# Layer-norm statistics aggregated on GpSimd from their halves, four buffers, activations one group later

## The chip, the cores and the metric

One Trainium2 chip, one core of it. The metric is the time of the whole kernel on the device in microseconds (us), as the median of several runs. Engines: TensorE (PE in the rows; PEld is its weight load), VectorE (DVE), ScalarE (ACT), GpSimd (POOL) and SyncE (SP, which here only issues DMAs). A trailing q (SPq) marks an engine's queue.

## The reference, cut to what matters

A graph network on 50000 nodes of 128 features with 100000 edges, sorted by their destination:

```python
def _layernorm(x, axis=-1, eps=1e-05):
    m = jnp.mean(x, axis=axis, keepdims=True)
    v = jnp.var(x, axis=axis, keepdims=True)
    return (x - m) / jnp.sqrt(v + eps)
...
h = jnp.maximum(_layernorm(x, axis=-1), 0.0)
x = x + _L0_gnn_ref(h, edge_index, ...)
h = jnp.maximum(_layernorm(x, axis=-1), 0.0)
x = x + _L1_gnn_ref(h, edge_index, ...)
```

The change touches only the first line that calls `_layernorm`: h = relu(layernorm(x)) for all nodes.

## The kernel before, in words

The program has a first part and four phases (three SAGE layers, phases 1 to 3, and the attention, phase C). The phases work on 196 tiles of 256 nodes; GpSimd gathers the rows of neighbours from a table in HBM, TensorE sums them by masks that VectorE makes. The table of phase 1 is `tab[0]`, which the first part writes: it holds relu(layernorm(x)).

The first part runs over 49 groups (`NSG`) of 1024 nodes, 8 nodes a partition (`GJ`). A group's input lies in one of 7 buffers (`GR`) of `x_g` and is normalised in place:

- SP (`sync_program`): `load_g(0..5)` are issued ahead; then for each group g it waits for `h_a` (normalised), issues the store to `tab[0]` (L443), waits for the store that freed the buffer of group g + 6, and issues the load of group g + 6 (L411).
- VectorE (`stats_g`, `scale_g`, L1013 to L1033): eight `bn_stats` (L1018) give six numbers per node: for the even and the odd half of its 128 features the count, the mean and the count times the variance. Eight `bn_aggr` (L1023) make mean and variance of them, `mv`, in two buffers. `scale_g` makes 1/std (L1030) and -mean/std (L1032). In the order of `groups(a, b)`, `scale_g(g - 1)` follows `stats_g(g)`.
- ScalarE (`scalar_program`): Sqrt of group g (L649), then the eight Relu activations of group g - 1 (L656), with scale 1/std and bias -mean/std.

Among the calls of `groups` VectorE also prepares the edges: it finds each tile's run of edges, packs each edge in a word, compacts the words in eight moves (`close_up`, L1112 and L1113: a mask of the words to move, and a predicated copy), and later makes the index lists from them (L1137 to L1147, L1155, L1156). These steps are spread by hand: between two moves stands one group (12 to 18), after the moves come the groups 19 to 24, then the index work, then the rest.

GpSimd serves that preparation: it gathers rows of `dst` (L565), the runs (L575), then waits for the end of the moves (`net_v`), stores the words to `packed` (L582), waits until that has landed, and gathers seven windows of it (L588). After that it waits for the branch flag `flag_rdy` and begins with the gathers of phase 1 (L621), which also wait for all stores of `tab[0]`.

After its last `scale_g` VectorE raises `flag_rdy`, works out each tile's degrees (L1201 to L1210, nine more moves), and makes the first masks (L1221), which the sums of phase 1 (L838) need.

Of the kernel before, what the change touches and what calls it, by code (L numbers as in the profile page):

```python
# [7 lines left out]
ALU = mybir.AluOpType  # L8
# [3 lines left out]
P = 128  # L12
N = 50000
E = 100000
D = 128
# [14 lines left out]
GTAIL = N - (NSG - 1) * SG * TILE  # L30
GR = 7
GAHEAD = 5
MOVES = 8
MOVES_S = 9
HALF = NG // 2
# [122 lines left out]
def build(nc, x, src, dst, wl1, bl1, wr1, wlh, blh, wrh, w_gat, att_s, att_d, bias, out):  # L158
# [11 lines left out]
    with ctx:  # L170
        def sb(name, shape, dt=F32):
            return ctx.enter_context(nc.sbuf_tensor(name, shape, dt))
# [112 lines left out]
        g_c = sage[:, 6912:7968].rearrange("p (r j c) -> p r j c", r=RING, j=2)  # L285
        xin = sb("xin", [P, RING, 2, D])
        mask = sb("mask", [P, MRING, TILE])
        bst = sb("bst", [P, GJ, 6])
        mv = sb("mv", [P, 2, GJ, 2])
        std = sb("std", [P, 2, GJ])  # L290
        rstd = sb("rstd", [P, 2, GJ])
        nmr = sb("nmr", [P, 2, GJ])
        own_c = own_w[:, :].rearrange("p (r j c) -> p r j c", r=DEEP, j=2)
        cut = cut_w[:, :].bitcast(BF16).rearrange("p (w n) -> p w n", w=WRING)
        prob = sage[:, 0:4608].rearrange("p (w n) -> p w n", w=MRING)
# [58 lines left out]
        def pair(bk, w=D, stride=D):  # L354
# [7 lines left out]
                 "st3 x1_v x1b_v stx0 stx1 "  # L362
                 "one_v turn cl0 cl1 cl2 cl3 cl4 cl5 cl6 cl7 cl8 cl9 cl10 cl11 cx0 cx1 cx2 cx3 cx4 cx5 cut_v sc_a zm_done "
                 "mx_v mt_a fs_v pf_a br_done hs_v pr_a t1_v "
                 "pv_done res_v cd_v bn_v out0 out1 out2 out3 zrow flag_v flag_ps wg_cp flag_rdy "
                 "ge_v ge_a ge_m gn_v gn_a "
                 "gn_m low_g edge_st prep_seq turn_v turn_s chain_v chain_ps shift_g").split()
        S = {n: sem(n) for n in names}
# [165 lines left out]
        def gpsimd_program(eng):  # L534
            g = S["const_g"]
            eng.memset(ident[:, :], 0.0).then_inc(g, 1)
            eng.iota(iota_i[:, :], pattern=[[1, RUN]], base=0, channel_multiplier=0).then_inc(g, 1)
            eng.iota(part_i[:, :], pattern=[[P, 2]], base=0, channel_multiplier=1).then_inc(g, 1)
            eng.wait_ge(g, 1)
            eng.affine_select(out=ident[:, :], in_=ident[:, :], compare_op=ALU.not_equal, fill=1.0,  # L540
                              base=0, pattern=[[-1, P]], channel_multiplier=1).then_inc(g, 1)
            eng.memset(shift_m[:, :], 0.0).then_inc(S["shift_g"], 1)
            eng.wait_ge(S["shift_g"], 1)
            eng.affine_select(out=shift_m[:, :], in_=shift_m[:, :], compare_op=ALU.not_equal, fill=1.0,
                              base=1, pattern=[[-1, HALF]], channel_multiplier=1).then_inc(S["shift_g"], 1)
            eng.memset(rows[:, :, :], 0.0).then_inc(S["zrow"], 1)
            eng.memset(low[:, :], 0.0).then_inc(S["low_g"], 1)
            eng.memset(g_row[:, :], 0.0).then_inc(S["low_g"], 1)
            eng.memset(g_dst[:, :], 0.0).then_inc(S["low_g"], 1)
            eng.memset(g_sum[:, :], 0.0).then_inc(S["low_g"], 1)  # L550
            eng.memset(g_new[:, :], 0.0).then_inc(S["low_g"], 1)
            eng.memset(g_node[:, :], 0.0).then_inc(S["low_g"], 1)
            eng.memset(g_x[:, :], 0.0).then_inc(S["low_g"], 1)
            eng.memset(g_init[:, :, :], 0.0).then_inc(S["low_g"], 1)
            eng.wait_ge(S["low_g"], 8)

            eng.affine_select(out=low[:, :], in_=low[:, :], compare_op=ALU.is_ge, fill=1.0,
                              base=0, pattern=[[1, P]], channel_multiplier=-1).then_inc(S["low_g"], 1)
            eng.memset(g_init[:, 1, D + 1:D + 2], -BIG).then_inc(S["low_g"], 1)
            eng.memset(g_node[:, D:D + 1], 1.0).then_inc(S["low_g"], 1)  # L560


            eng.wait_ge(S["prep_v"], 1)
            for q in range(2):
                eng.indirect_dma_start(out=row_d[:, q, :], out_offset=None,  # L565
                                       in_=dst.rearrange("(p a) -> p a", a=NAT),
                                       in_offset=bass.IndirectOffsetOnAxis(ap=row_i[:, q:q + 1], axis=0)
                                       ).then_inc(S["row_ld"], 16)

            eng.wait_ge(S["prep_v"], 2)  # L570
            eng.wait_ge(S["edge_st"], 64)
            view = [a.rearrange("(p a) -> p a", a=RUN + 1) for a in edges]
            for q in range(2):
                for a, to in zip(view, (run_s, run_d)):
                    eng.indirect_dma_start(out=to[:, q, :], out_offset=None, in_=a,  # L575
                                           in_offset=bass.IndirectOffsetOnAxis(ap=start_i[:, q:q + 1], axis=1)
                                           ).then_inc(S["run_ld"], 16)


            eng.wait_ge(S["net_v"], 1)  # L580
            eng.wait_ge(S["front_d"], 32)
            eng.dma_start(packed[FRONT:FRONT + NG * RUN].rearrange("(u e) -> u e", u=HALF),  # L582
                          word[:, :, :].rearrange("u q e -> u (q e)")).then_inc(S["pk_st"], 16)
            eng.wait_ge(S["pk_st"], 16)
            blocks = packed.rearrange("(p a) -> p a", a=P)
            to = [head[:, k, :] for k in range(4)] + [tail[:, 0, :], tail[:, 1, :], head[:, 4, :]]
            for k in range(7):
                eng.indirect_dma_start(out=to[k], out_offset=None, in_=blocks,  # L588
                                       in_offset=bass.IndirectOffsetOnAxis(ap=slice_i[:, k:k + 1], axis=1)
                                       ).then_inc(S["win_ld"], 16)  # L590
            eng.wait_ge(S["flag_rdy"], 1)
            ok = eng.value_load(flag[0:1, 0:1], min_val=0, max_val=1)
            with eng.If(ok):
                fast_gpsimd(eng)
            with eng.Else():
                general_gpsimd(eng)
# [34 lines left out]
        def scalar_program(eng):  # L631
# [9 lines left out]
                eng.wait_ge(S["wt_ps"], 8)  # L641
                eng.activation(wg[:, D:D + 2], bank[0][:, 0:2], ACT.Copy).then_inc(S["wg_cp"], 1)

            for g in range(NSG + 1):
                if g == GAHEAD:
                    weights()
                if g < NSG:
                    eng.wait_ge(S["ln_v"], g + 1)
                    eng.activation(std[:, g % 2, :], mv[:, g % 2, :, 1], ACT.Sqrt, bias=eps[:, 0:1]  # L649
                                   ).then_inc(S["ln_a"], 1)  # L650
                o = g - 1
                if o >= 0:

                    eng.wait_ge(S["nmr_v"], o + 1)
                    for j in range(GJ):
                        a = eng.activation(x_g[:, o % GR, j * D:(j + 1) * D], x_g[:, o % GR, j * D:(j + 1) * D],  # L656
                                           ACT.Relu, bias=nmr[:, o % 2, j:j + 1], scale=rstd[:, o % 2, j:j + 1])
                    a.then_inc(S["h_a"], 1)

            eng.wait_ge(S["flag_rdy"], 1)  # L660
# [310 lines left out]
        def vector_program(eng):  # L971
# [41 lines left out]
            def stats_g(g):  # L1013

                eng.wait_ge(S[f"xg{g % GR}"], 16 * (g // GR + 1))
                wait(eng, S["ln_v"], g)
                for j in range(GJ):
                    m = eng.bn_stats(bst[:, j, :], x_g[:, g % GR, j * D:(j + 1) * D])  # L1018
                m.then_inc(S["bn_v"], 1)
                wait(eng, S["ln_a"], g - 1)  # L1020
                eng.wait_ge(S["bn_v"], g + 1)
                for j in range(GJ):
                    m = eng.bn_aggr(mv[:, g % 2, j, :], bst[:, j, :])  # L1023
                m.then_inc(S["ln_v"], 1)

            def scale_g(g):

                eng.wait_ge(S["ln_a"], g + 1)
                wait(eng, S["h_a"], g - 1)
                eng.reciprocal(rstd[:, g % 2, :], std[:, g % 2, :]).then_inc(S["rs_v"], 1)  # L1030
                eng.wait_ge(S["rs_v"], g + 1)
                eng.scalar_tensor_tensor(nmr[:, g % 2, :], mv[:, g % 2, :, 0], -1.0, rstd[:, g % 2, :], ALU.mult,  # L1032
                                         ALU.mult).then_inc(S["nmr_v"], 1)  # L1033

            def groups(a, b):

                for g in range(a, b):
                    stats_g(g)
                    if g:
                        scale_g(g - 1)  # L1040
            groups(0, 1)


# [114 lines left out]


            groups(29, NSG)  # L1160
            scale_g(NSG - 1)
            eng.sem_inc(S["flag_rdy"], 1)
            ok = eng.value_load(flag[0:1, 0:1], min_val=0, max_val=1)
# [6 lines left out]
        def fast_vector(eng, op, close_up):  # L1170
            eng.wait_ge(S["low_g"], 11)

            def stats(g, k, tile, at):

                wait(eng, S["ln_v"], k)
                for j in range(2):
                    m = eng.bn_stats(bst[:, j, :], tile[:, at, j, :])
                m.then_inc(S["bn_v"], 1)

            def stats_end(g, k):  # L1180

                eng.wait_ge(S["bn_v"], k + 1)
                if g.i is not None:
                    eng.sem_inc(S["turn_v"], 1)
                for j in range(2):
                    m = eng.bn_aggr(mv[:, g.b, j, :], bst[:, j, :])
                m.then_inc(S["ln_v"], 1)

            def scale(g, k):
# [601 lines left out]
```

## Time and profile before

| what | us |
|---|---|
| three runs, median (lowest to highest) | 3117.99 (3116.34 to 3125.95) |
| the profiled execution, its time | 3122.33 |
| the profiled execution, its span from the first to the last instruction | 3120.2 |
| VectorE busy | 1977.0 (63%) |
| ScalarE busy | 1408.4 (45%) |
| GpSimd busy | 1834.2 (59%) |
| TensorE matmul busy | 2053.8 (66%) |

A row of the timeline gives the start in us, the busy time, the engine, the line of the kernel, the operation with out<-in, the shapes and the count of like instructions merged in the row; in brackets stands how long the engine was idle before it and what ended that. Busy times of merged instructions overlap a little, so the difference of two starts is the better price. GpSimd's spans are rough.

### The profile page before, as it was taken

To read this page: it belongs to the slowest core of one execution; us is meant where nothing else is said; L and a number is where in the kernel's file an instruction comes from. 1 tells how busy PE (TensorE), PEld (TensorE's weight loads), DVE (VectorE), ACT (ScalarE), POOL (GpSimd) and SP (SyncE) were. 2 spreads that over 40 slices of the span, in tenths; PEclk is the share of its full clock that TensorE was granted. 3 is DMA by queue.
4 is the path that set the end of the run, shared out by engine and by line. 5 is a ranking of instruction groups with operands and counts; after the bars stand their busy time and mean duration, and the time that the engine had idled before them with its cause. 6 is when DMAs were issued, how large, how long until landed. Compare 5 with 4: busy or idle time off the path is not lost. (4 is left out here: it accounts for less than half of the span.)

```text
span 3120.2 us, 51333 instructions
## 1 busy us (share of the span) xinstructions
PE 2053.8 (66%) x12372; PEld 1776.5 (57%) x12372; DVE 1977.0 (63%) x8287; ACT 1408.4 (45%) x3735; POOL 1834.2 (59%) x1800
## 2 busy tenths in 40 slices
PE   0004777877774767676766888898885565555555
PEld 0003666766664665565655777777774454555554
DVE  8975444444452444444454888888885777777777
ACT  4791333333330222222222555555555666666665
POOL 1007666666647766666646666666663566666664
PEclk9998889889896898888887999999997778778778
DMA  6774666666664666666664777777775455655555
GB/s 216 241 278 109 191 192 191 194 189 192 194 198 113 195 199 188 192 198 184 203 199 122 219 217 222 221 219 222 221 219 148 125 150 148 151 144 150 147 150 134
DMA packets 600968, 576.10 MB, mean 185 GB/s; under 512 B 83395, under 2 KB 561301, under 8 KB 600640
## 3 DMA queue, kind: packets, MB, share of 16 engines
q1 hardware_dynamic: 402272, 337.58, 36.8%
q0 software_dynamic: 57280, 105.90, 15.6%
q10 hardware_dynamic: 141120, 129.32, 12.1%
q8 instruction: 107, 1.75, 0.2%
q14 instruction: 189, 1.55, 0.2%
HBM read 378.74 MB, written 207.75 MB: 188 GB/s over the span
## 5 line engine op out<-in xcount | busy, mean ns | idle before, releaser
L621 POOL DMA_INDIRECT rows<-tab,idx x1323 | 1370.2, 1036 | 832.2 <-issue 355.4
L838 PE MATMUL bank<-mask,rows 128*128 128x128 f32 (+1 forms) x3528 | 695.8, 338 | 169.2 <-issue 123.2
L1241 DVE TENSOR_TENSOR sage<-bank,sage 128x256 f32<-128x256 f32 x588 | 248.4, 422 | 837.8 <-remote 526.1
L838 PEld LDWEIGHTS bank<-mask,rows 128*128 128x128 f32 x3528 | 596.7, 212 | 233.6 <-issue 169.7
L621 POOL DMA_INDIRECT rows<-tab_c,idx x441 | 444.2, 1007 | 320.6 <-issue 124.6
L709 ACT ACTIVATE sage<-bank,b_col 128x256 f32<-128x256 f32 x392 | 185.2, 473 | 818.1 <-remote 498.7
L1221 DVE TENSOR_SCALAR mask<-iota,dcol 128x256 f32<-128x256 f32 (+1 forms) x1323 | 410.0, 343 | 0.1
L939 PE MATMUL bank<-ident,mask 128*128 128x128 f32 x784 | 164.9, 347 | 295.9 <-issue 208.1
L863 PE MATMUL bank<-sage,wcat 128*128 128x256 f32 x784 | 266.5, 425 | 51.6 <-issue 43.3
L872 PE MATMUL bank<-ident,sage 128*128 128x128 f32 x784 | 173.2, 306 | 188.2 <-issue 103.4
L939 PEld LDWEIGHTS bank<-ident,mask 128*128 128x128 f32 x784 | 109.9, 175 | 323.7 <-issue 225.7
L872 PEld LDWEIGHTS bank<-ident,sage 128*128 128x128 f32 x784 | 148.7, 202 | 247.1 <-issue 218.7
L769 ACT ACTIVATE mask<-cut_w,rows 128x256 f32<-128x256 bf16 (+1 forms) x441 | 186.2, 475 | 190.8 <-issue 176.4
L949 PE MATMUL bank<-rows,sage 128*128 128x131 f32 x1568 | 267.2, 327 | 1.9 <-ACT sage L789 1.9
L864 PE MATMUL bank<-sage,wcat 128*128 128x256 f32 x784 | 259.6, 414 | 1.8 <-issue 1.8
L949 PEld LDWEIGHTS bank<-rows,sage 128*128 128x128 f32 x1568 | 250.5, 241 | 2.2 <-ACT sage L789 2.2
L1252 DVE SCALAR_TENSOR_TENSOR sage<-sage 128x256 f32<-128x256 f32 x588 | 246.5, 419 | 4.8 <-ACT sage L709 4.8
L1247 DVE TENSOR_TENSOR sage<-sage 128x256 f32<-128x256 f32 x588 | 246.8, 420 | 1.6 <-DMA sage<-inv_d 1.3
L1423 DVE TENSOR_REDUCE mx<-bank 128x2 f32<-128x512 f32 x196 | 134.6, 687 | 140.4 <-remote 82.5
L678 ACT ACTIVATE sage<-sage,nmr,rstd 128x128 f32<-128x128 f32 x392 | 172.3, 487 | 48.0 <-issue 27.5
L903 PE MATMUL bank<-wcat,sage 128*128 128x128 f32 x784 | 184.3, 317 | 4.1 <-issue 4.0
L716 ACT ACTIVATE sage<-bank 128x256 f32<-128x256 f32 x392 | 149.1, 380 | 82.7 <-remote 53.9
(210 smaller groups left out, 3406.3 us busy)
## 6 DMA issues: line engine op xcount, KB each, us to landing
sage<-inv_d SPq DMA_DIRECT2D x588, 128.0 KB
turned<-sage ACTq DMA_DIRECT2D x392, 128.0 KB
tab<-sage ACTq DMA_DIRECT2D x392, 128.0 KB
sage<-turned SPq DMA_DIRECT2D x392, 128.0 KB
tab_c<-sage ACTq DMA_DIRECT2D x196, 132.0 KB
own_w<-tab_c SPq DMA_DIRECT2D x196, 132.0 KB
tab<-sage SPq DMA_DIRECT2D x49, 512.0 KB, 3.5
xin<-tab SPq DMA_DIRECT2D x196, 128.0 KB
```

The source lines that it names most:

```text
L621: eng.indirect_dma_start(out=rows[:, s.win[w], 0:width], out_offset=None, in_=table, in_offset=bass.IndirectOffsetOnAxis(ap=idx[:, s.w + w ...
L769: m = eng.activation(score[:, s.sw + w, a:b], cut[:, s.win[w], a:b], ACT.Identity, bias=rows[:, s.win[w], D:D + 1])
L838: m = eng.matmul(to[:, a:b], rows[:, s.win[w], 0:D], mask[:, s.mw[w], c:c + b - a], start=(w == 1), stop=(w == 2))
L863: eng.matmul(to, wcat[:, ph - 1, D:2 * D], own_t[:, o.v, :], start=True, stop=False)
L864: eng.matmul(to, wcat[:, ph - 1, 0:D], agg_t[:, o.r, :], start=False, stop=True).then_inc(S["dense_done"], 1)
L872: m = eng.transpose(ps_n[o.b][:, j * P:(j + 1) * P], new_t[:, o.v, :].rearrange("p (n j) -> p j n", j=2)[:, j, :], ident[:, :])
L939: m = eng.transpose(ps_z[s.t % 3][:, j * TILE + n * P:j * TILE + (n + 1) * P], score[:, s.sw + j + n, (1 - n) * P:(2 - n) * P], ident[:, :])
L949: m = eng.matmul(ps_o[o.k][:, j * TILE:j * TILE + D + 3], prob[:, o.sw + j + n, (1 - n) * P:(2 - n) * P], rows[:, o.win[j + n], 0:D + 3], ...
L1221: m = eng.tensor_scalar(to[:, g.mw[w], a:b], io[:, a:b], node, None, ALU.is_equal)
L1241: eng.tensor_tensor(agg_t[:, o.r, :], ps[:, 0:TILE], own_t[:, o.v, :], ALU.add).then_inc(S["sum_v"], 1)
L1247: eng.tensor_tensor(agg_t[:, o.r, :], agg_t[:, o.r, :], inv_b[:, o.r, :], ALU.mult).then_inc(S["t_v"], 1)
L1252: eng.scalar_tensor_tensor(at, at, 0.01, at, ALU.mult, ALU.max).then_inc(S["l_v"], 1)
```

## The change

VectorE no longer runs `bn_aggr` in the first part. For each group GpSimd makes, with six small operations on 128 x 8 numbers, the sum of the halves' means (`sum_m`, twice the mean) and 128 times the variance (`var_n`): the halves' counts times variances added, plus D/4 times the square of the means' difference. It raises `ln_v` itself. ScalarE's Sqrt takes `var_n` with scale 1/128; `scale_g` takes `sum_m` with -0.5. The statistics and what follows have four buffers (`LN_RING`) in place of one or two. `scale_g(g - 2)` now follows `stats_g(g)`, and on ScalarE the activations of group g - 2 follow the Sqrt of group g. GpSimd's aggregation stands at three places of its program: group 0 ahead of the gathers of the runs, groups 1 to 18 behind them, groups 19 to 48 behind the window gathers. The later layer norm (phase 3) is as before, with the first of the four buffers.

```diff
+LN_RING = 4
...
-        bst = sb("bst", [P, GJ, 6])
+        bst = sb("bst", [P, LN_RING, GJ, 6])
...
+            def aggregate(a, b):
+
+                done = S["agg_g"]
+                for g in range(a, b):
+                    r = g % LN_RING
+                    eng.wait_ge(S["bn_v"], g + 1)
+                    wait(eng, S["nmr_v"], g - LN_RING + 1)
+                    eng.tensor_tensor(half_d[:, :], bst[:, r, :, 1], bst[:, r, :, 4], ALU.subtract).then_inc(done, 1)
+                    eng.tensor_tensor(half_q[:, :], bst[:, r, :, 2], bst[:, r, :, 5], ALU.add).then_inc(done, 1)
+                    eng.tensor_tensor(sum_m[:, r, :], bst[:, r, :, 1], bst[:, r, :, 4], ALU.add).then_inc(done, 1)
+                    eng.wait_ge(done, 6 * g + 3)
+                    eng.tensor_tensor(half_d[:, :], half_d[:, :], half_d[:, :], ALU.mult).then_inc(done, 1)
+                    eng.wait_ge(done, 6 * g + 4)
+                    eng.tensor_scalar(half_d[:, :], half_d[:, :], D / 4.0, None, ALU.mult).then_inc(done, 1)
+                    eng.wait_ge(done, 6 * g + 5)
+                    eng.tensor_tensor(var_n[:, r, :], half_d[:, :], half_q[:, :], ALU.add).then_inc(done, 1)
+                    eng.wait_ge(done, 6 * g + 6)
+                    eng.sem_inc(S["ln_v"], 1)
...
+            aggregate(0, 1)
             eng.wait_ge(S["prep_v"], 2)
...
+            aggregate(1, 19)
             eng.wait_ge(S["net_v"], 1)
...
+            aggregate(19, NSG)
             eng.wait_ge(S["flag_rdy"], 1)
...
-            for g in range(NSG + 1):
+            for g in range(NSG + 2):
...
-                    eng.activation(std[:, g % 2, :], mv[:, g % 2, :, 1], ACT.Sqrt, bias=eps[:, 0:1]
-                                   ).then_inc(S["ln_a"], 1)
-                o = g - 1
+                    eng.activation(std[:, g % LN_RING, :], var_n[:, g % LN_RING, :], ACT.Sqrt, bias=eps[:, 0:1],
+                                   scale=1.0 / D).then_inc(S["ln_a"], 1)
+                o = g - 2
...
-                wait(eng, S["ln_v"], g)
+                wait(eng, S["ln_v"], g - LN_RING + 1)
                 for j in range(GJ):
-                    m = eng.bn_stats(bst[:, j, :], x_g[:, g % GR, j * D:(j + 1) * D])
+                    m = eng.bn_stats(bst[:, g % LN_RING, j, :], x_g[:, g % GR, j * D:(j + 1) * D])
                 m.then_inc(S["bn_v"], 1)
-                wait(eng, S["ln_a"], g - 1)
-                eng.wait_ge(S["bn_v"], g + 1)
-                for j in range(GJ):
-                    m = eng.bn_aggr(mv[:, g % 2, j, :], bst[:, j, :])
-                m.then_inc(S["ln_v"], 1)
...
-                wait(eng, S["h_a"], g - 1)
+                wait(eng, S["h_a"], g - LN_RING + 1)
...
-                    if g:
-                        scale_g(g - 1)
+                    if g > 1:
+                        scale_g(g - 2)
...
+            scale_g(NSG - 2)
             scale_g(NSG - 1)
```

## Rows read from the trace of the kernel before

**Rows 1.** Busy time by stretch (us, then each engine's busy us and count), first part.

```profile
100.00:110.00 10.00, 0.00 (x0) 0.00 (x0) 9.59 (x42) 6.96 (x18) 0.00 (x0) 1.00 0.59 206
...
200.00:210.00 10.00, 0.00 (x0) 0.00 (x0) 7.90 (x58) 10.00 (x29) 0.00 (x0) 1.00 0.91 321
```

**Rows 2.** Who waited for whom in 0 to 270 us (total, times, longest).

```profile
ACT std L649 <- DVE mv L1023: 59.0, 15, 13.8
```

**Rows 3.** Timeline of all engines, 252 to 284 us.

```profile
252.62 2.33 DVE L1221 TENSOR_SCALAR mask<-iota,dcol 128x128 f32<-128x128 f32 x9
...
253.50 2.07 PE L838 MATMUL bank<-mask,rows 128*128 128x256 f32 x6 [19.50 <-DVE mask L1221]
...
281.31 0.42 DVE L1241 TENSOR_TENSOR sage<-bank,sage 128x256 f32<-128x256 f32 x1 [10.77 <-remote]
```

**Rows 4.** Timeline of VectorE, 110 to 290 us: last move, index work, degrees.

```profile
115.84 1.35 DVE L1113 COPY_PREDICATED word<-bit,word 98x1024 int32<-98x1024 int32 x1
...
135.54 0.82 DVE L1137 TENSOR_TENSOR after<-iota,lead 98x640 f32<-98x640 f32 x1
...
142.40 1.65 DVE L1018 BATCH_NORM_STATS2 bst<-sage 128x6 f32<-128x128 f32 x8 [0.21 <-DVE src_f L1147]
...
222.35 1.49 DVE L1201 TENSOR_TENSOR cut_w<-cut_w,own_w 98x1280 f32<-98x1280 f32 x1 [1.46 <-issue]
```

**Rows 5.** Timeline of GpSimd, 0 to 300 us.

```profile
2.06 0.17 POOL L542 MEMSET shift_m<- 98x98 f32 x1
2.38 0.27 POOL L544 TENSOR_SCALAR_AFFINE_SELECT shift_m<-shift_m 98x98 f32<-98x98 f32 x1
...
7.36 0.10 POOL L560 MEMSET mask<- 128x1 f32 x1
...
117.54 0.62 POOL L582 DMA_DIRECT2D packed<-word  x1 [85.77 <-DVEq L1118]
121.68 1.03 POOL L588 DMA_INDIRECT head<-packed,slice_i  x1 [3.52 <-DMA packed<-word]
...
129.33 0.96 POOL L588 DMA_INDIRECT head<-packed,slice_i  x1 [0.30 <-issue]
230.09 1.03 POOL L621 DMA_INDIRECT rows<-tab,idx  x1 [99.80 <-DMA tab<-sage]
...
238.20 2.11 POOL L621 DMA_INDIRECT rows<-tab,idx  x1 [0.30 <-issue]
```

**Rows 6.** Timeline of ScalarE, 0 to 270 us.

```profile
121.38 0.30 ACT L649 ACTIVATE std<-mv,eps 128x8 f32<-128x8 f32 x1 [2.95 <-DVE mv L1023]
...
144.82 0.30 ACT L649 ACTIVATE std<-mv,eps 128x8 f32<-128x8 f32 x1 [3.62 <-DVE mv L1023]
...
220.13 0.32 ACT L649 ACTIVATE std<-mv,eps 128x8 f32<-128x8 f32 x1
220.32 6.29 ACT L656 ACTIVATE sage<-sage,nmr,rstd 128x128 f32<-128x128 f32 x16
```

**Rows 7.** Timeline of VectorE, one group between two moves.

```profile
87.43 1.64 DVE L1018 BATCH_NORM_STATS2 bst<-sage 128x6 f32<-128x128 f32 x8
89.18 0.64 DVE L1023 BATCH_NORM_AGGREGATE mv<-bst 128x2 f32<-128x6 f32 x8
89.74 0.17 DVE L1030 RECIPROCAL rstd<-std 128x8 f32<-128x8 f32 x1
...
90.03 0.82 DVE L1112 TENSOR_SCALAR bit<-word 98x1272 int32<-98x1272 int32 x1
90.88 1.63 DVE L1113 COPY_PREDICATED word<-bit,word 98x1272 int32<-98x1272 int32 x1
```

**Rows 8.** DMA issues of 0 to 230 us (count, KB each, median us to landing).

```profile
tab<-sage SPq DMA_DIRECT2D x49, 512.0 KB, 3.5
sage<-in_x SPq DMA_DIRECT2D x48, 512.0 KB, 5.0
```

**Rows 9.** Timeline of VectorE, a move beside the gathers.

```profile
232.80 1.65 DVE L1113 COPY_PREDICATED ends<-bit,ends 98x1272 int32<-98x1272 int32 x1
```

More of the change, by code:

```diff
@@ L287, in build @@
         mask = sb("mask", [P, MRING, TILE])
-        bst = sb("bst", [P, GJ, 6])
+        bst = sb("bst", [P, LN_RING, GJ, 6])
+        half_d = sb("half_d", [P, GJ])
+        half_q = sb("half_q", [P, GJ])
+        sum_m = sb("sum_m", [P, LN_RING, GJ])
+        var_n = sb("var_n", [P, LN_RING, GJ])
         mv = sb("mv", [P, 2, GJ, 2])
-        std = sb("std", [P, 2, GJ])
-        rstd = sb("rstd", [P, 2, GJ])
-        nmr = sb("nmr", [P, 2, GJ])
+        std = sb("std", [P, LN_RING, GJ])
+        rstd = sb("rstd", [P, LN_RING, GJ])
+        nmr = sb("nmr", [P, LN_RING, GJ])
         own_c = own_w[:, :].rearrange("p (r j c) -> p r j c", r=DEEP, j=2)
@@ L364, in build @@
                  "mx_v mt_a fs_v pf_a br_done hs_v pr_a t1_v "
-                 "pv_done res_v cd_v bn_v out0 out1 out2 out3 zrow flag_v flag_ps wg_cp flag_rdy "
+                 "pv_done res_v cd_v bn_v out0 out1 out2 out3 zrow agg_g flag_v flag_ps wg_cp flag_rdy "
                  "ge_v ge_a ge_m gn_v gn_a "
@@ L656, in scalar_program @@
                         a = eng.activation(x_g[:, o % GR, j * D:(j + 1) * D], x_g[:, o % GR, j * D:(j + 1) * D],
-                                           ACT.Relu, bias=nmr[:, o % 2, j:j + 1], scale=rstd[:, o % 2, j:j + 1])
+                                           ACT.Relu, bias=nmr[:, o % LN_RING, j:j + 1],
+                                           scale=rstd[:, o % LN_RING, j:j + 1])
                     a.then_inc(S["h_a"], 1)
@@ L1015, in stats_g @@
                 eng.wait_ge(S[f"xg{g % GR}"], 16 * (g // GR + 1))
-                wait(eng, S["ln_v"], g)
+                wait(eng, S["ln_v"], g - LN_RING + 1)
                 for j in range(GJ):
-                    m = eng.bn_stats(bst[:, j, :], x_g[:, g % GR, j * D:(j + 1) * D])
+                    m = eng.bn_stats(bst[:, g % LN_RING, j, :], x_g[:, g % GR, j * D:(j + 1) * D])
                 m.then_inc(S["bn_v"], 1)
-                wait(eng, S["ln_a"], g - 1)
-                eng.wait_ge(S["bn_v"], g + 1)
-                for j in range(GJ):
-                    m = eng.bn_aggr(mv[:, g % 2, j, :], bst[:, j, :])
-                m.then_inc(S["ln_v"], 1)
             def scale_g(g):
                 eng.wait_ge(S["ln_a"], g + 1)
-                wait(eng, S["h_a"], g - 1)
-                eng.reciprocal(rstd[:, g % 2, :], std[:, g % 2, :]).then_inc(S["rs_v"], 1)
+                wait(eng, S["h_a"], g - LN_RING + 1)
+                eng.reciprocal(rstd[:, g % LN_RING, :], std[:, g % LN_RING, :]).then_inc(S["rs_v"], 1)
                 eng.wait_ge(S["rs_v"], g + 1)
-                eng.scalar_tensor_tensor(nmr[:, g % 2, :], mv[:, g % 2, :, 0], -1.0, rstd[:, g % 2, :], ALU.mult,
-                                         ALU.mult).then_inc(S["nmr_v"], 1)
+                eng.scalar_tensor_tensor(nmr[:, g % LN_RING, :], sum_m[:, g % LN_RING, :], -0.5,
+                                         rstd[:, g % LN_RING, :], ALU.mult, ALU.mult).then_inc(S["nmr_v"], 1)
             def groups(a, b):
@@ L1176, in stats @@
                 for j in range(2):
-                    m = eng.bn_stats(bst[:, j, :], tile[:, at, j, :])
+                    m = eng.bn_stats(bst[:, 0, j, :], tile[:, at, j, :])
                 m.then_inc(S["bn_v"], 1)
@@ L1185, in stats_end @@
                 for j in range(2):
-                    m = eng.bn_aggr(mv[:, g.b, j, :], bst[:, j, :])
+                    m = eng.bn_aggr(mv[:, g.b, j, :], bst[:, 0, j, :])
                 m.then_inc(S["ln_v"], 1)
```

## The prediction

> **What bounds the kernel now.** I read the stretches of 10 us first, to see which engine is full when. The change touches only the first part, which ends near 227 of 3120.2 us, so the question is what sets its end and who waits for that. Up to about 142 us VectorE is full (9.59 of 10 us at 100 to 110) and ScalarE is not (6.96); later ScalarE is full, 10.00 of 10 at 200 to 210, and VectorE is not (7.90) [rows 1]. The waits of the first 270 us say it too: ScalarE waited 15 times for the aggregated statistics, 59.0 us [rows 2], the last time at 144.82 [rows 6].
>
> Then the hand-over to phase 1. TensorE's first sums waited 19.5 us for VectorE's first masks at 252.62 [rows 3], which stand at the end of a block on VectorE that began at 222.35 [rows 4], 30.27 us of own work. The gathers had begun at 230.09 [rows 5], 22.5 us before the masks. So the end of the first part that counts is VectorE's release (its last scale, which waits for the last Sqrt on ScalarE, 220.13 [rows 6]); the stores of the last group set only the gathers' start, which has slack (its price if that slack were gone: as much as ScalarE's end moves).
>
> **What the change takes off VectorE.** One group between two moves of the compaction (L1112 and L1113): statistics at 87.43, aggregation at 89.18, reciprocal at 89.74, the next work at 90.03 [rows 7]: 2.60 us. Without the aggregation the eight statistics need about 1.60 (1.64 busy, the next one overlapping a little), reciprocal and shift 0.29: 1.89. Saved 0.71 a group; the bounds are 0.56 (the aggregation alone) and 0.75 (nothing of the overlap lost). Group 0 lies in a wait for a transfer. Groups 1 to 18 stand before the end of the last move, which ends at 115.84 + 1.35 = 117.19 [rows 4]: 18 x 0.71 = 12.8, so it ends at 104.4.
>
> **What it puts on GpSimd.** Six small operations a group, three of them each behind a wait for the one before. The trace has no such arithmetic on GpSimd. Nearest rows: an affine select took 0.27, 0.15 after the end of the operation that it waited for (2.06 + 0.17 to 2.38) [rows 5]. I take 0.2 each, since eight elements are fewer than 98: 0.1 to wake, three back to back 0.6, three times 0.15 + 0.2, and 0.25 for the last wait and the increment: 2.0 us from the statistics to the standard deviation's start. Bounds: 1.2 (0.10 each) and 2.5 (0.27 each and no overlap); the far bound is the only long operation in that queue, an indirect DMA of 0.96 [rows 5], 0.96 x 6 + 0.85 = 6.6. The affine select is the nearest in kind, so 2.0. `aggregate(1, 19)` stands behind the four gathers of the runs as well; the lateness of ScalarE that this makes is swallowed in the idle time that comes next.
>
> **Where the gain goes.** GpSimd runs its program in order, and `aggregate(19, NSG)` stands behind the store of `packed` and the seven window gathers. Before: the store at 117.54 (0.35 after the last move), landed and first gather at 121.68, last gather ending 129.33 + 0.96 = 130.29 [rows 5]. That is 12.75 us, which nothing in the change shortens. After: 104.4 + 0.35 + 12.75 = 117.5; group 19 is aggregated at 117.5 + 0.3 + 2.0 = 119.8, and Sqrt(19) starts there. Before it started at 121.38 [rows 6]. What is queued behind that wait: on ScalarE the normalisation of groups 17 and later, on SP their stores and, behind those, the loads of groups 23 and later; on VectorE, groups 21 and 22 (scale(19) needs Sqrt(19)). VectorE's 12.8 us shrink to 1.6 at this point.
>
> **One group later costs one group.** From Sqrt(19) on, 31 groups were left to normalise (18 to 48); now 32 (17 to 48). A group on ScalarE costs (220.13 - 144.82) / 23 = 3.274 us [rows 6].
>
> **The second stall.** Before, ScalarE idled 3.62 us ahead of Sqrt(25) at 144.82 [rows 6], since VectorE did 135.54 to 142.40, 6.86 us, of index work between groups 24 and 25 [rows 4]. After, the ring of seven input buffers binds earlier: the load of group 24 follows the store of group 18. Relu(17) 120.1 to 123.3, Relu(18) to 126.6, load issued 0.4 later, 5.0 us to landing [rows 8]: 132.0. Statistics to 133.6, scale 0.3, index work 6.86, statistics of group 25 to 142.4, GpSimd 2.0: Sqrt(25) at 144.4. ScalarE was done with its six groups at 119.8 + 6 x 3.27 = 139.4 and idles 5.0. So Sqrt(25) moves from 144.82 to 144.4, by -0.4. A load lands sooner where the queue is emptier, though not sooner than a store of the same size, 3.5 [rows 8]; that makes it -0.4 to -1.9, and I take -0.8, nearer to the loads' own row.
>
> **The end.** 23 groups on, Sqrt(48) moves by the same -0.8, and so does VectorE's release. ScalarE's end moves by -0.8 + 3.27 = +2.5, to 229.1 from 220.32 + 6.29 = 226.61 [rows 6], and the gathers' start with it; that costs nothing while 20 us of masks' work still follow. Taking the aggregation from groups 26 to 48 gives nothing: there ScalarE is full and VectorE is not [rows 1].
>
> Sum: -0.8 us on a profiled execution of 3122.3 (span 3120.2 and 2.1 around it): 3121.5. The three timed runs have a median of 3117.99, 4.3 below the profiled one, so I forecast 3117.2, say **3117**. About 0.3% (9.4 us) is what a measurement of this kernel can tell from no change.
>
> **A rule against the change.** The Trainium skill (SBUF — State Buffer, section "Who interferes with whom") says that VectorE operations with two SBUF inputs, or in a 2-port mode, and GpSimd operations that read SBUF exclude each other for a whole instruction. What this case shows: gathers beside the moves took 2.11 instead of 0.96 us [rows 5], but the copy_predicated beside them took 1.65 against 1.63 for the same shape without GpSimd [rows 7, 9]: GpSimd gave way, VectorE did not. By the rule the aggregation would be held during each move (0.82 + 1.63 us [rows 7]); for group 18 that puts its last operations, some 1.0 us, behind the last move and ahead of the store of `packed`, and the sum would be -0.8 + 1.0 = +0.2. By the trace the gathers' delay agrees with the rule, and VectorE's unchanged 1.65 does not say that it waits; whether it does is a rival below.
>
> **Rivals.**
> 1. *GpSimd's chain is longer than ScalarE's group (slower).* Place: from group 25 on. In steady state the load of group n leaves 0.4 us after Relu(n-6), lands 5.0 later, statistics 1.7, GpSimd A, and Sqrt(n) is due three ScalarE groups (9.8) after Relu(n-6): slack 9.8 - 7.1 - A = 2.7 - A. Beyond A = 2.7 the ring costs about a quarter of the excess per group, beyond 3.27 GpSimd's own queue costs all of it. At A = 4: (4 - 3.27) x 30 groups = 22: about 3139; at 6.6 about 100 us more. For it: no arithmetic of GpSimd is in the trace, and the far bound is 6.6. Against: its small operations there take 0.17 to 0.27. Chance 0.12.
> 2. *VectorE is held by GpSimd.* If each group's six operations cost VectorE 0.3 us (two or three collisions of 0.1), 18 x 0.3 = 5.4 of the 12.8 are lost ahead of `packed`, and all after it moves by as much: 3117 + 5 = 3122. For it: the shift and the moves have two inputs. Against: 1.65 beside 1.63. Chance 0.15; within 0.3%.
> 3. *The start of phase 1 falls otherwise.* After the masks VectorE waited 10.77 us at one place, 281.31 [rows 3], for sums. Gathers 2.5 us later and masks 0.8 earlier may make such waits shorter or longer, up to about that size: 3106 or 3128. Chance 0.1 each way; half of each is beyond 0.3%.
> 4. *It does what it says but VectorE's gain arrives.* That takes an early Sqrt(19), so it would need `packed` and the windows in a few us in place of 12.75; nothing shortens them. 12.8 less the 3.3 of the extra group is 9.5: 3108. Chance 0.03.
>
> **How the numbers follow.** The forecast itself 0.5, with its bounds: A from 1.2 to 2.5 gives -1.7 to +1, saving 0.56 to 0.75 a group gives +2.7 to -0.7: 3114 to 3121. Faster by over 0.3%: half of one side of rival 3 and rival 4, 0.08, and 0.02 for the spread of the runs: 0.10. Slower: rival 1 and half of the other side of rival 3, 0.17, and 0.02: 0.19. Same: 0.71. The range takes in rivals 2 and 3 and the short end of rival 1: 3106 to 3133.
>
> **What would show it.** Right: VectorE's last move ends near 104 to 106; GpSimd's seven gathers end near 118; ScalarE idles 10 to 13 us ahead of one Sqrt near 119 and 4 to 6 ahead of another near 144; the block L1201 of before starts at 220 to 223. Wrong: six GpSimd operations taking over 2.7 us a group from 150 us on, with ScalarE idle ahead of every Sqrt; the moves longer than 1.63; no gap near 107 to 119.

## The result, and the profile after

The changed kernel takes 3129.71 us (median) against 3119.42 us for the kernel before: a ratio of 1.0031, 95% interval 1.0023 to 1.0040, some 9.7 us slower (7.2 to 12.5). The forecast was 3117 us, 0.8 us less than before, so no change that a measurement could tell. The profiled execution of the changed kernel took 3129.59 us, with a span of 3127.8 against 3120.2 before: the two profiles differ by 7.6 us, most of the loss.

First the waits of the first 240 us (engine, line, what it waited for: us in total, times, longest). They answer to [rows 2].

```profile
ACT std L676 <- POOLq L585: 69.1, 18, 17.3
DVE bst L1046 <- DMA sage<-in_x: 39.8, 24, 5.8
```

ScalarE waits 10 us more than before (69.1 against 59.0), now for GpSimd; the longest wait, 17.3 us, is ahead of Sqrt(1). VectorE, which hardly waited for loads before (1.1 us in all), now waits 24 times for the next group's load: it is often ahead, as the change wants, but ahead of data.

The timeline of VectorE (start, us, engine, line, operation; in brackets the idle time before it and what ended it):

```profile
57.60 1.64 DVE L1046 BATCH_NORM_STATS2 bst<-sage 128x6 f32<-128x128 f32 x8 [5.75 <-DMA sage<-in_x]
...
88.90 1.65 DVE L1046 BATCH_NORM_STATS2 bst<-sage 128x6 f32<-128x128 f32 x8
90.45 0.19 DVE L1053 RECIPROCAL rstd<-std 128x8 f32<-128x8 f32 x1
90.68 0.17 DVE L1055 SCALAR_TENSOR_TENSOR nmr<-sum_m,rstd 128x8 f32<-128x8 f32 x1
90.78 0.81 DVE L1135 TENSOR_SCALAR bit<-word 98x1264 int32<-98x1264 int32 x1
...
108.77 1.39 DVE L1136 COPY_PREDICATED word<-bit,word 98x1024 int32<-98x1024 int32 x1
...
228.30 1.49 DVE L1225 TENSOR_TENSOR cut_w<-cut_w,own_w 98x1280 f32<-98x1280 f32 x1 [1.46 <-issue]
...
258.66 2.35 DVE L1245 TENSOR_SCALAR mask<-iota,dcol 128x128 f32<-128x128 f32 x9
```

A group between two moves now takes 90.78 - 88.90 = 1.88 us against 2.60 [rows 7]: the saving is there, 0.72 us. The last move ends at 110.16, 7.0 us earlier than before [rows 4], not 12.8: at 57.60 VectorE stood still for 5.75 us, for the load of group 7.

GpSimd in the same execution: the first aggregation, two operations of one beside a move (the mask at 86.33, the copy at 87.18), the tail of group 18's, the store of `packed`, the first and last window gather, group 19's first operation, the first two gathers of phase 1.

```profile
15.39 0.22 POOL L575 TENSOR_TENSOR half_d<-bst 128x8 f32<-128x8 f32 x1
...
16.62 0.20 POOL L583 TENSOR_TENSOR var_n<-half_d,half_q 128x8 f32<-128x8 f32 x1
...
86.34 0.86 POOL L576 TENSOR_TENSOR half_q<-bst 128x8 f32<-128x8 f32 x1
...
87.45 1.43 POOL L579 TENSOR_TENSOR half_d<-half_d 128x8 f32<-128x8 f32 x1
...
110.60 0.20 POOL L583 TENSOR_TENSOR var_n<-half_d,half_q 128x8 f32<-128x8 f32 x1
111.51 0.68 POOL L608 DMA_DIRECT2D packed<-word  x1 [0.71 <-POOL var_n L583]
117.27 1.04 POOL L614 DMA_INDIRECT head<-packed,slice_i  x1 [5.08 <-DMA packed<-word]
...
124.96 0.96 POOL L614 DMA_INDIRECT head<-packed,slice_i  x1 [0.30 <-issue]
125.94 0.23 POOL L575 TENSOR_TENSOR half_d<-bst 128x8 f32<-128x8 f32 x1
...
239.14 2.31 POOL L648 DMA_INDIRECT rows<-tab,idx  x1 [13.93 <-DMA tab<-sage]
241.76 2.19 POOL L648 DMA_INDIRECT rows<-tab,idx  x1 [0.31 <-issue]
```

And ScalarE: Sqrt(1), the first normalisation (before it began at 29.54), the two stalls, and the end.

```profile
34.53 0.30 ACT L676 ACTIVATE std<-var_n,eps 128x8 f32<-128x8 f32 x1 [17.32 <-POOLq L585]
...
37.87 3.17 ACT L683 ACTIVATE sage<-sage,nmr,rstd 128x128 f32<-128x128 f32 x8
...
127.47 0.30 ACT L676 ACTIVATE std<-var_n,eps 128x8 f32<-128x8 f32 x1 [13.21 <-POOLq L585]
...
150.82 0.30 ACT L676 ACTIVATE std<-var_n,eps 128x8 f32<-128x8 f32 x1 [3.64 <-POOLq L585]
...
226.12 0.29 ACT L676 ACTIVATE std<-var_n,eps 128x8 f32<-128x8 f32 x1
226.31 9.33 ACT L683 ACTIVATE sage<-sage,nmr,rstd 128x128 f32<-128x128 f32 x24
```

Sqrt(48) is 5.99 us late, and three normalisations follow it instead of two (9.33 against 6.29), so ScalarE's groups end at 235.64, 9.03 us late [rows 6]. The first gather of phase 1 is 9.05 us late, the first masks 6.04 [rows 3, 5]. From then on the lateness stays: gather 31 of phase 1 is 8.9 us late, gather 61 9.0, gather 111 8.0, the last one of phase 1 11.7 and the last one of the kernel 7.4. What comes and goes on the way is of the size by which two executions of the kernel before differ there (up to 8 us), so the profiles show the loss made in the first part and carried on; a loss of some us later would not be seen in them. Two questions follow: why Sqrt(19) came at 127.47 and not at 119.8, and why phase 1 didn't swallow a late start.

### The profile page after: what moved, and what is told of

Read it like the earlier page. It is cut to its first block and busy times, and to the rows that moved or that the text cites. A ratio compares the mean times of both kernels' runs of the same rounds, so it can differ in the third digit from the quotient of the medians.

```text
span 3127.8 us, 51278 instructions
## 1 busy us (share of the span) xinstructions
PE 2057.3 (66%) x12372; PEld 1783.9 (57%) x12372; DVE 1946.6 (62%) x7895; ACT 1404.1 (45%) x3735; POOL 1926.0 (62%) x2094
## 5 line engine op out<-in xcount | busy, mean ns | idle before, releaser
L866 PE MATMUL bank<-mask,rows 128*128 128x128 f32 (+1 forms) x3528 | 704.1, 340 | 172.6 <-issue 127.0
L817 ACT ACTIVATE sage<-cut_w,ed 128x256 f32<-128x256 bf16 (+1 forms) x441 | 184.2, 473 | 3.7 <-DVE ed L1469 2.4
```

Source lines behind the costliest of these rows:

```text
L866: m = eng.matmul(to[:, a:b], rows[:, s.win[w], 0:D], mask[:, s.mw[w], c:c + b - a], start=(w == 1), stop=(w == 2))
```

## Experiments: what sets the start of phase 1

Each run is timed beside the kernel before; ratios are to it, and times are compared only within such a group of runs, since the kernel before took 3088 us in the first group of experiments and 3119 to 3123 in the others. The theories: **G**, the gathers set phase 1's pace, so ScalarE's end counts; **M**, the masks set it, as the prediction had it.

**Gathers late, alone.** Before, with GpSimd held ahead of the first gather.

```diff
...
                         eng.wait_ge(S[f"hg{g}"], 16 * len(range(g, NSG, GR)))
+                    for k in range(9):
+                        wait(eng, S["idle_s"], k)
+                        eng.memset(idle[:, :], 0.0).then_inc(S["idle_s"], 1)
```

> The kernel before with nine memsets of 1024 numbers on GpSimd ahead of its first gather of phase 1, about 9 us; VectorE is untouched. Theory G (the gathers' start sets the pace of phase 1): the time is 7 to 9 us above the kernel before. Rival M (the masks' start sets it, and the gathers have 20 us of slack, as the prediction had it): 0 to 2 us.

Measured: 1.0024 (1.0012 to 1.0035), +7.4 us. The first gather came at 240.43, 10.3 us late; VectorE's release (222.03) and the masks (253.33) were within 0.8 us of before. Time is lost with the masks in their place: the gathers do not have the slack that the prediction gave them.

**Masks late, alone.** Before, with VectorE held ahead of the block that precedes the masks.

```diff
...
+            for k in range(6):
+                op(eng.memset(idle[:, :], 0.0))
             op(eng.tensor_tensor(in_tile[:, :, :], in_tile[:, :, :], valid[:, :, :], ALU.subtract))
```

> Before, with six memsets of 128x1024 on VectorE ahead of the block that comes before the first masks; GpSimd and ScalarE untouched. So the masks of phase 1 start some 6 us later (258 to 259 instead of 252.6) and the gathers as before (230.1). Theory G (the first gather's time sets phase 1, the masks have slack): 0 to +2 us on the median. Theory M (the masks set it, as the prediction had it): +5 to +7 us. Both resources near their bound: +3 to +5 us.

Measured: 1.0007 (0.9995 to 1.0019), +2 us: no difference that can be told from none, though the masks came at 259.55, 6.9 us late. M would have carried those 6.9 us on, and the interval ends at +5.9: M falls, though not by much.

**Both late.** The two edits together, with nothing of the change.

> Before, with both delays at once: nine memsets on GpSimd ahead of phase 1's first gather (about 10 us) and six on VectorE ahead of the masks (about 7 us); statistics and order of the groups as before. Alone, the late gathers had lost 6.2 us by gather 30, the late masks 3.2 us. Theory B (gathers' start and masks' start both lie within about 4 us of setting phase 1, and the kernel after moves both: +9.0 and +6.0 us): gather 30 comes 8 to 11 us late and the time grows by 8 to 11 us, about as much as in the kernel after, with nothing of the change in it. Theory G alone (the masks have slack): the same +6 to +8 us as with the late gathers alone. If part of the loss of the kernel after lies behind phase 1, in its code, this run stays clearly under +9.

**The kernel after, again**, in the same group of runs.

> The kernel after, unchanged, beside the other runs of this call. Expected: +8 to +11 us against before, Sqrt(19) some 6 us later than before, the end of ScalarE's groups +9, the first gather +9 and the masks +6, as in its first profile.

Measured: both late 1.0025 (1.0014 to 1.0036), +7.8 us; the kernel after 1.0024 (1.0009 to 1.0040), +7.5 us. Both lie just under the 8 to 11 us expected. Two delays put into the kernel before cost as much as the whole change, so nothing of the loss needs to lie behind the start of phase 1.

How a late start is passed on is seen in GpSimd's timeline. Its rows at the start of phase 1 with the gathers late:

```profile
240.43 1.38 POOL L625 DMA_INDIRECT rows<-tab,idx  x1 [0.16 <-issue]
242.12 1.25 POOL L625 DMA_INDIRECT rows<-tab,idx  x1 [0.30 <-issue]
243.67 1.89 POOL L625 DMA_INDIRECT rows<-tab,idx  x1 [0.30 <-issue]
...
250.97 1.00 POOL L625 DMA_INDIRECT rows<-tab,idx  x1 [0.31 <-issue]
```

and with the masks late:

```profile
235.13 2.17 POOL L622 DMA_INDIRECT rows<-tab,idx  x1 [0.30 <-issue]
237.60 2.23 POOL L622 DMA_INDIRECT rows<-tab,idx  x1 [0.30 <-issue]
240.13 2.21 POOL L622 DMA_INDIRECT rows<-tab,idx  x1 [0.30 <-issue]
```

GpSimd issues the first 34 to 36 gathers one behind the other without a wait: 1.00 us each and 0.30 between them, 39.1 us for thirty. Only beside VectorE's moves (up to 250 in the kernel before) does one take up to 2.3 us. Its places for gathered rows hold twelve tiles; when they are full, it waits for TensorE's sums, 3.5 us ahead of gather 37 in the kernel before and some 2 us after about every nine gathers from there. So the start of gather 31 is the start of the first, plus 39.1, plus what the moves hold:

| run | first gather | gather 31 | held by the moves | gather 31 against before | ratio |
|---|---|---|---|---|---|
| before | 230.09 | 276.38 | 7.2 | | |
| gathers late | 240.43 | 282.58 | 3.0 | +6.2 | 1.0024 |
| masks late | 229.90 | 279.67 | 10.7 | +3.3 | 1.0007 |
| both late | 241.41 | 286.78 | 6.3 | +10.4 | 1.0025 |
| after | 239.14 | 285.32 | 7.1 | +8.9 | 1.0031 |

That goes with the two single delays: late gathers escape some of the moves (3.0 instead of 7.2 us of holding), late moves hold more gathers (10.7). By these rows the late block weighs through its moves; that it weighs through nothing else is not shown.

**Before, unchanged**, in the group of runs that held the late masks and the spread orders below.

> The kernel before, unchanged, profiled on the chip of the experiments, so that the starts of phase 1's gathers in the other runs have a partner on the same chip. Expected: up to the end of ScalarE's group stage as in the first profile (Sqrt(19) at 121.4, ScalarE's end at 226.6, VectorE's release at 222.4, first gather at 230.1, each within 0.5 us). If the chip itself is what makes the whole execution some 30 us shorter, the difference arises after the first gather.

Its profile has the first gather at 231.68 and Sqrt(25) 1.7 us later than the first profile: two executions of one kernel differ by 1.6 to 2 us at this place, and shifts below that say nothing. Its gather 31 comes at 278.23; against it each difference in the table is 1.9 us less. The expected agreement within 0.5 us was too narrow. This run fell in a group in which the kernel before took its usual 3122 us, so where the 30 us of the first group were saved stays open.

## Experiments: where the saving went

**GpSimd's queue.** After, with the aggregations of groups 19 to 23 put between the store of `packed` and the window gathers.

```diff
+            aggregate(19, 21)
             eng.wait_ge(S["pk_st"], 16)
...
+                if k % 2:
+                    aggregate(21 + k // 2, 22 + k // 2)
-            aggregate(19, NSG)
+            aggregate(24, NSG)
```

> The changed kernel with GpSimd's aggregation of groups 19 to 23 moved forward: 19 and 20 while the store of packed lands, 21, 22, 23 between the window gathers. Theory Q (the place of the aggregation in GpSimd's program made the 13.2 us idle of ScalarE ahead of Sqrt(19)): Sqrt(19) starts near 115 instead of 127.5, the later idle ahead of Sqrt(25) grows from 3.6 to 5 or 6, ScalarE's end moves from 235.6 to about 225, and the time is 9 to 11 us below the changed kernel, within 3 us of the kernel before. Rival P (GpSimd's arithmetic itself, its latency and its collisions with VectorE, is what costs): the idle stays or reappears at the next groups and less than 4 us come back.

ScalarE in that run:

```profile
114.72 0.30 ACT L679 ACTIVATE std<-var_n,eps 128x8 f32<-128x8 f32 x1 [0.91 <-POOLq L585]
...
131.72 0.30 ACT L679 ACTIVATE std<-var_n,eps 128x8 f32<-128x8 f32 x1 [2.43 <-POOLq L585]
...
143.54 0.30 ACT L679 ACTIVATE std<-var_n,eps 128x8 f32<-128x8 f32 x1 [5.10 <-POOLq L585]
```

Sqrt(19) comes at 114.72 instead of 127.47 and its stall of 13.21 us is gone, as the queue theory says. But nearly half of it returns: up to Sqrt(25) ScalarE now waits 1.25, 2.43 and 5.10 us where it waited 3.64, the 2.43 behind a load that VectorE waited 2.60 us for, the 5.10 behind the index work, in which VectorE waited 3.92 us for the windows. ScalarE ends at 228.20, later than the 225 expected. Ratio 1.0015 (1.0003 to 1.0026): about half of the loss is taken back, where nearly all was expected, and nothing is won. The time is 4.6 us above before (0.9 to 8.0), with gather 31 only 1.3 us late.

**The second group of lag.** After, with activations and scales one group late, as before.

```diff
-            for g in range(NSG + 2):
+            for g in range(NSG + 1):
...
-                o = g - 2
+                o = g - 1
...
```

> The changed kernel with the activations and scales of group g-1 again behind the statistics of group g; GpSimd and the four buffers stay. Theory L (the activations one group later make the load of group 7 late, VectorE's 5.75 us wait at 57.6, and leave one more group, 3.27 us, at the end): no wait of more than 1 us at group 7, the last move ends at 105 to 107 instead of 110.2, Sqrt(19) at 122 to 124, ScalarE's end at 227 to 230, the time 6 to 9 us below the changed kernel. Rival P: the last move and ScalarE's end stay within 2 us of the changed kernel's, as does the time.

Measured: 1.0026 (1.0016 to 1.0036). The wait for group 7's load is gone, yet the last move still ends at 109.91: VectorE now waits for ScalarE instead, 3.44 us at 33.52 (Sqrt(1), which waits for an aggregation behind the four gathers of the runs) and 1.29 us at 58.34. So taking the lag away alone moves the early loss from the load's wait to waits for ScalarE, the longer of them behind GpSimd's queue again, and Sqrt(19) still comes at 127.42. Of the 6 to 9 us expected back, 1 or 2 came. ScalarE's end moved to 232.81, 2.8 us earlier than after, about the group that is no longer left over.

**Aggregation back on VectorE.** After, with four buffers and two groups of lag, but `bn_aggr` on VectorE.

> The changed kernel with the aggregation back on VectorE (bn_aggr, four buffers) and none on GpSimd; the activations stay one group later. Theory L: VectorE still waits for the load of group 7, 1 to 4 us (it comes there later by itself), no 13 us idle ahead of Sqrt(19), one more group at the end: ScalarE's end 5 to 7 us later than before's 226.6, the time 5 to 7 us above the kernel before. Rival P (only GpSimd's part costs): the time within 2 us of the kernel before.

Measured: 1.0033 (1.0020 to 1.0046), more than expected. ScalarE's end is 5.1 us later than before (231.69), as expected, and gather 31 is 4.8 us late; the time lost, 6 to 14 us, is more than that shows; the interleaved run looks alike, but its interval allows for none. **Where the tiles lie** could have done it, so the kernel before was run with the larger tiles and no other change:

> Before, with the tiles of the statistics as large as in the kernel after (and the three new ones there, unused), so that every tile behind them lies where it lies in the kernel after; no instruction changes. In the interleaved run and in the run with the aggregation back on VectorE the time was 3 to 5 us more than the starts of gathers and masks would give. Theory S (where the tiles lie costs something in the later phases): +2 to +5 us. Theory Q (it costs nothing): within 1.5 us of before, and those 3 to 5 us stay unexplained.

Measured: 0.9994 (0.9983 to 1.0004). The places cost nothing that can be told (at most 1.2 us), and the rest of that run's loss, at least 1.4 us, stays unexplained.

**The order put right.** After, with one group of lag, groups 1 and 2 aggregated between the run gathers, groups 34 to 38 around `packed` and the windows, and VectorE's index work, the same instructions, given out at some 1.45 us behind each group's statistics instead of in blocks. `index_work` is the old code with the cost of each instruction yielded behind it; where the results of a transfer or of TensorE are needed, the driver goes on with the next group.

```diff
...
+            work, spent = index_work(), 0.0
+            for g in range(1, NSG):
+                stats_g(g)
+                while g > 2 and spent < PACE * (g - 2):
+                    cost = next(work, None)
...
+                scale_g(g - 1)
```

> After, with three things put right: ScalarE's activations and VectorE's scales lag one group instead of two; GpSimd's queue takes groups 1 and 2 between the run gathers and groups 34 to 39 around the packed store and the window gathers; and VectorE's index work, unchanged, is spread at about 1.45 us behind each group's statistics instead of standing in blocks. Theory Q (the saving of 0.71 us a group was real and was lost because ScalarE starved behind blocks of index work and behind GpSimd's queue): ScalarE is fed nearly without a gap from about 45 us on, ends its groups at 200 to 212 us (before 226.6, after 235.6), the first gather comes at 203 to 215 and the masks at 225 to 240, and the time falls by 12 to 22 us against before. Rival L (the loads of the ring, which follow the stores, hold VectorE however the work is ordered): ScalarE's end 215 to 225, time -2 to -10 us. Rival R (the whole time does not follow the start of phase 1): an early end, and a time within 5 us of before.

**The same order without the change.** Before, with only the index work spread.

> Before, with only the index work spread in the same way; the statistics are aggregated on VectorE as before, with two buffers. It tells apart what of the run before comes from the order and what from GpSimd's aggregation. VectorE then has about 2.6 us a group and 55 us of index work: 48 x 2.6 + 55 + 27 = 207 us at best. Theory Q: ScalarE ends at 208 to 217, so 5 to 10 us later than with GpSimd's aggregation, and the time falls by 8 to 16 us against before. If the aggregation on GpSimd is worth nothing even when the order is right, the two end within 2 us of each other.

**The same order with two groups of lag.**

> The run with index work spread and GpSimd's aggregation, but with activations and scales two groups late, as in the kernel after. With the order right the second group of lag is the only difference: in the beginning Relu(0) comes a group later and with it the store and the reload of the ring's first buffer. Theory L2 (that second group was part of the loss): ScalarE's end 2 to 5 us later than with one group (209.2 there), time -11 to -15 us against before. If the lag alone costs nothing: within 1.5 us of the run with one group, -15 to -19 us.

| run | ScalarE's end | first gather | ratio (95%) |
|---|---|---|---|
| order right, GpSimd aggregates, lag 1 | 209.17 | 212.66 | 0.9948 (0.9932 to 0.9965) |
| order right, GpSimd aggregates, lag 2 | 213.88 | 217.37 | 0.9950 (0.9933 to 0.9967) |
| order right, VectorE aggregates | 219.62 | 223.10 | 0.9967 (0.9953 to 0.9981) |
| before | 226.61 | 230.09 | 1 |
| after | 235.64 | 239.14 | 1.0031 (1.0023 to 1.0040) |

Busy time by stretch, first of the spread order with GpSimd aggregating, then of the spread order without (length; then PE, PE's loads, VectorE, ScalarE, GpSimd with counts; clock, DMA share, GB/s):

```profile
60.00:100.00 40.00, 0.66 (x4) 0.49 (x4) 37.88 (x147) 38.20 (x105) 21.43 (x72) 1.00 0.96 306
100.00:140.00 40.00, 0.00 (x0) 0.00 (x0) 37.82 (x130) 39.01 (x108) 25.47 (x70) 1.00 0.96 303
```

```profile
60.00:100.00 40.00, 0.46 (x2) 0.40 (x2) 37.77 (x204) 34.03 (x92) 0.00 (x0) 1.00 0.83 289
100.00:140.00 40.00, 0.20 (x2) 0.09 (x2) 37.87 (x189) 32.47 (x88) 0.00 (x0) 1.00 0.74 250
```

and of the kernel after:

```profile
60.00:100.00 40.00, 0.66 (x4) 0.49 (x4) 38.20 (x124) 28.69 (x77) 23.81 (x55) 1.00 0.69 237
100.00:140.00 40.00, 0.00 (x0) 0.00 (x0) 22.02 (x92) 24.38 (x67) 21.19 (x55) 1.00 0.60 204
```

From 60 to 140 us ScalarE is busy for 77 of 80 us in the first, 66.5 in the second and 53 in the kernel after. VectorE is as full in both of the first two, and there the saved time comes through: the first gather is 10.4 us earlier with GpSimd aggregating. In time that is 0.9948 against 0.9967; the intervals overlap a little, so the size is not settled, and the two lags can't be told apart by time, though the lag moves the first gather by 4.7 us. With the order right and GpSimd aggregating, the kernel beats before by 0.5%, and after by more. What of that comes from GpSimd's order and what from the spread index work was not run apart. The next bound is near: in those stretches the DMA engines are 96% busy, and ScalarE itself 39.01 of 40 us.

## Why the prediction was wrong

**The step that failed first: "that costs nothing while 20 us of masks' work still follow".** The gathers' start was given slack because TensorE's first sums waited for masks. That is true of the first sums alone. The gathers are a chain of their own on GpSimd, the first 34 to 36 of them issued one each 1.30 us with no gap, and with the masks in their place gathers 10.3 us late cost 7.4 us. A row was there: VectorE waited 5.10 us at 269.33 and 10.77 at 281.31, long after the masks; the prediction had the second [rows 3] and left it as a rival without asking for whom that wait was.

It was for TensorE, but not for gathered rows. These are TensorE's sums of the fifth and sixth tile before:

```profile
263.47 1.11 PE L838 MATMUL bank<-mask,rows 128*128 128x256 f32 x6 [0.85 <-issue]
...
269.86 1.16 PE L838 MATMUL bank<-mask,rows 128*128 128x256 f32 x6 [4.19 <-issue]
```

By the program TensorE begins a tile's sums only when its rows are there, and it began the fifth tile's at 263.47; the signal of their end, which released VectorE at 281.31, is in the trace at 281.29. In all fourteen traces the signals for the fifth and sixth tile come 9 to 25 us after the sums began, and the sixth's when GpSimd has issued 36 gathers and stops (8.7 to 11.0 us after gather 31). So a late start of the gathers makes these sums late; why the signals come with the end of the gathers, and not of the sums, is open.

By its own number for ScalarE's end the forecast would have been +2.5 and not -0.8, and rival 3, which allowed up to 3128 (a chance of 0.1, half of it beyond 0.3%), was the nearest to what came.

**The second: "the lateness of ScalarE that this makes is swallowed in the idle time that comes next".** On ScalarE it was; on SP it was not. The first normalisation began at 37.87 instead of 29.54, since Sqrt(1) and Sqrt(2), whose aggregations stood behind the run gathers on GpSimd, both had to come first; before, only Sqrt(1) had to. The load of group 7 reuses the first ring buffer and stands on SP's queue behind the store of group 1: issued at 44.70 instead of 40.83, it landed some 12.9 us later, at 57.6, where the median of all loads is 5.0 [rows 8]. VectorE was 4.4 us ahead at 51.85 and 1.3 us behind at 57.60. That is 5.75 us of the 12.8. The prediction worked the ring out at group 24 and not at its first turn, and with the median landing time, where the loads issued from 27 to 54 us landed 8.9 to 9.7 us later in the kernel before too. The run with one group of lag had no such wait and yet its last move ended at 109.91, with VectorE waiting for ScalarE: the same lateness, by another way.

Sqrt(19), forecast 119.8 and found at 127.47, then comes to a sum:

| term | forecast | found | difference |
|---|---|---|---|
| end of the last move | 104.4 | 110.16 | +5.8 |
| from there to the store of `packed` | 0.35 | 1.35 | +1.0 |
| store to first window gather | 4.14 | 5.76 | +1.6 |
| window gathers | 8.61 | 8.67 | +0.1 |
| aggregation, up to Sqrt(19) | 2.3 | 1.53 | -0.8 |

Together +7.7. The prediction held the 4.14 us of the store for fixed ("nothing in the change shortens"); it was lengthened. What did it is not shown. (Its lower bound for GpSimd's chain, 1.2 us at 0.10 an operation, is 1.4 by its own terms; nothing hangs on it.)

**Point by point, the rest.**
- Saving per group: forecast 0.71, found 0.72. Right.
- GpSimd's chain: forecast 2.0 us (1.2 to 2.5), found 1.5 with GpSimd alone (15.39 to Sqrt(0) at 16.91), about 1.7 per group in a row (127.63 to 129.30). Rival 1, 2.7 and more, did not come: from Sqrt(25) to Sqrt(48) ScalarE took (226.12 - 150.82) / 23 = 3.274 us a group, as before.
- GpSimd's order: right in kind. ScalarE idled 13.21 us ahead of Sqrt(19), forecast 10 to 13; the run with the aggregations interleaved shows that the queue was the cause.
- The second stall: forecast 5.0, found 3.64. ScalarE came to it 6 us late; that this made it smaller is not shown.
- One group more: forecast 3.27, found 9.33 - 6.29 = 3.04.
- VectorE held (rival 2): a move of 98x1272 took 1.68 against 1.63 [rows 7]. 0.05 a group, not 0.3. It is GpSimd that gave way: its operations of 0.2 us took 0.86 beside the mask of a move and 1.43 beside its copy.
- The rule of the Trainium skill (SBUF — State Buffer, "Who interferes with whom") gave +1.0 us between the last move and the store of `packed`. Found: +1.0. Here the trace agrees with it: an operation of group 18 (L579) took 1.14 us beside the last move, and the store waited for that group's last one. The forecast's sum should have taken it in; by the trace of before the gathers' delay had pointed the same way.

With what was found put in for both steps, the old working adds up: Sqrt(48) +6.0, one group more +3.0, and the gathers, and with them the time, +9; measured were 9.7 us (7.2 to 12.5) and in the second group of runs 7.5.

## What to carry to other kernels

A resource has slack only if its own queue has gaps behind the wait: read the issuing engine's timeline past the first consumer (here GpSimd's gathers, back to back for over 40 us) before a late start is called free. When work moves to another engine, follow everything in that engine's queue order and then the queues behind it (ScalarE's late result, SP's store, the ring's reload) at the first turn of each ring, not only in steady state. A saving on a full engine reaches the end only if the next engine is fed evenly: giving out the same index work in pieces behind each group, with GpSimd's queue reordered to match, turned a loss of 0.3% into a gain of 0.5%; the pieces alone gave the kernel before 0.3%.

## What the runs showed of the hardware that was not expected

- Small operations on GpSimd, 128x8 in f32: 0.20 to 0.24 us each, starts 0.165 us apart back to back and 0.29 to 0.32 us apart with a wait on the one before.
- Beside VectorE's moves an indirect DMA takes GpSimd up to 2.3 us to issue instead of 1.0, and an operation of 0.2 us up to 1.6; the moves lengthen by 0.05 us at most in the rows compared. In phase 1 this holding comes to 3.0 to 10.7 us in thirty gathers, by how the two lie to each other.
- A load of 512 KB landed 12.9 us after its issue near 45 us, against a median of 5.0.
- At the start of phase 1 TensorE's signals for the fifth and sixth tile come 9 to 25 us after their sums began, in every trace, while GpSimd issues gathers without a gap; the cause is open.
